# Differential attention: plain and transposed scores on 32-row tiles of TensorE that alternate, with the causal mask still one whole-array product per unit

## The chip, the cores and the metric

The kernel runs on one core of a Trainium2 chip. The metric is the device time of one execution in microseconds (us), the median over runs; lower is better. The names of the engines here: PE is TensorE (PEld are its weight loads), DVE is VectorE, ACT is ScalarE, POOL is GpSimd, SP is SyncE, which issues most of the DMAs.

## What is computed

The program is six layers over 16 sequences of 256 tokens with 128 features: a mixture of experts, a differential attention, the mixture of experts again, a quantized feed-forward layer, a linear attention and the feed-forward layer again. The change is in the differential attention alone. Cut to what matters:

```
q = (x @ Wq.T + bq).reshape(B, S, 16, 16)      # 16 heads, two branches of 8 each
k = (x @ Wk.T + bk).reshape(B, S, 16, 16)
q1, q2 = rope(q[..., :8]), rope(q[..., 8:])
k1, k2 = rope(k[..., :8]), rope(k[..., 8:])
a1 = softmax(mask(q1 @ k1.T / sqrt(8)))         # causal
a2 = softmax(mask(q2 @ k2.T / sqrt(8)))
out = (a1 - lam[head] * a2) @ v
out = rmsnorm_per_head(out) * head_norm_w * 0.8
x = x + out @ Wo.T + bo
```

So there are 32 score maps of 256 by 256 per sequence (16 heads, two branches), each with an inner dimension of 8.

## The kernel before, in words

**Packing.** The numbers of one map are held as 32 rows: 8 rows of the rounded q or k, 8 rows of the same again, 8 rows of the rounding rest, one row for the (negated) row maximum, and rows of zero. `q_pack` and `k_pack` hold 32 maps of 32 numbers; four maps together are one chunk of 128, so there are 8 chunks (`CH`). TensorE transposes the chunks, and ACT copies them out of PSUM as `qT`, `qmT` (the q with the maximum in it) and `kT`. Map m lies in chunk m // 4, in rows 32·(m % 4) to 32·(m % 4) + 31 of it.

**One map at a time with the whole array.** The products in the kernel before use all 128 rows. So that only one map of a chunk counts, `k_one` (L1496) holds four copies of `kT`; in copy r all rows but those of map r are zero. Two ACT instructions zero `k_one` at the start (L1797, one for each of its two halves), and for every sequence SP copies the rows of `kT` to it with 8 DMAs (L1645), each of which counts up `k_one_ready`.

**Three passes.** For each sequence there are plain scores (`scores`, L2168: queries on the partitions, so that DVE can take the maximum of each row along the free dimension, `maxima`, L1911), and transposed scores (`scores_T`, L2195: keys on the partitions, with the maximum already in the product; ACT takes the exponential, L1766, POOL zeroes the masked triangle, L1701). The product with v (`values`, L2212) follows. It runs on column tiles: 128 rows by 32 columns, four of them side by side, in f32.

**Units.** A sequence is cut into 24 units (`STEPS`) of 512 columns of PSUM. A unit of plain scores is first a product of the identity with the causal mask (L2183: 256 columns, for units 0 to 15; L2186: 512 columns, for units 16 to 23), over which then 2 products of 256 columns, or 4 of 128 columns, are accumulated (L2191). A unit of transposed scores is 2 products of 256 columns or 4 of 128 (L2208), without a mask. Plain scores go to the two banks of `s_ps`, transposed ones to the two banks of `st_ps`, by the parity of the unit; unit u of `scores` waits for the maximum of unit u - 2 (`max_ready`), unit u of `scores_T` for the exponential of unit u - 2 (`exp_ready`).

**The pipeline over sequences.** In turn `it` four sequences are in work: A (= it; normalisation, projection, rotation, packs), B (= it - 1; plain scores), C (= it - 2; transposed scores and the product with v) and D (= it - 3; the rest of the product with v, the norm, the output projection, and the routing of the next layer's tokens). Each engine runs a loop over u = 0 to 23, written out by hand, with the work of A, B, C and D put at chosen values of u; there are 19 turns. TensorE's order in a turn (`turn`, L2270) is: `scores(B, u)`, at u = 0 the transposes of the finished q pack (L2281), `scores_T(C, u)`, at even u the product with v (`values`), and then what else belongs to this u: the transposes of `oT` (L2334, u = 5 and 17), the projections (L2352, L2354, u = 7 and 10; the first product of each has an operand of 64 rows), transposes at u = 13 (L2361), the output projection at u = 15 (L2379, L2380), transposes of the packs (L2395, L2406, L2416, u = 15 and 19 to 22). DVE and ACT have the counterpart of this order: DVE takes `maxima(B, u)` first in each u, then the copy of `oT` (u = 3 and 14, L2109), the weighing of the output (u = 6 and 18, L1923 and L1926), the rotation (u = 8 and 11, L1952 and L1954) and the rest; ACT takes the exponential of `(C, u)` first, then among others the copy of `qmT` (u = 1, L1769) and the copy of the new v (u = 9 and 12, L1807). Each engine takes its instructions in this order, so one that waits holds up all behind it.

In this kernel a product with a 32-column result or a 64-row operand already changes how the array is divided; all plain and transposed scores use it whole:

```
for i in range(n):
    c, r = divmod(m0 + i, 4)
    last = nc.tensor.matmul(out[:, i * wd:(i + 1) * wd], qT[:, par, c, j * P:(j + 1) * P],
                            k_one[:, par, r, c, 0:wd], start=False, stop=True, ...)
```

Of the kernel before, what the change touches and what calls it, by code (L numbers as in the profile page):

```python
# [6 lines left out]
F32 = mybir.dt.float32  # L7
# [8 lines left out]
P = 128  # L16
# [1410 lines left out]
def diff_attention(nc, tag, x, ident, neghalf, made, later, ew, routed):  # L1427
# [32 lines left out]
    with ExitStack() as ctx:  # L1460
# [32 lines left out]
        kT = nm.sb("kT", [P, CH, S], F16)  # L1493


        k_one = nm.sb("k_one", [P, 2, 4, CH, S], F16)  # L1496
# [64 lines left out]
        k_one_ready = [nm.sem("k_one_ready_0"), nm.sem("k_one_ready_1")]  # L1561
# [60 lines left out]
        def unit(u):  # L1622

            half, k = divmod(u, HALF)
            if k < 4:
                return 1, 16 * half + 4 * k, 4
            return 0, 16 * half + 2 * (k - 4), 2

        @block.sync
        def _(sp):  # L1630
            sp.wait_ge(packs_ready, 6)

            def turn(A, B, C, D, par):
                if A is None:
                    return
                if below(A, 2) and A == 1:
                    sp.wait_ge(packs_ready, 7)
# [14 lines left out]
            for half in range(2):  # L1652
                sp.wait_ge(k_one_ready[half], NB * 64)
# [5 lines left out]
        def _(pool):  # L1659
# [19 lines left out]
            pool.wait_ge(packs_ready, 4)  # L1679
# [60 lines left out]
        def _(a):  # L1740
# [14 lines left out]
            def turn(A, B, C, D, par):  # L1755
                norms, routes, places, sends = groups(D)
                for u in range(STEPS):
# [34 lines left out]
                    if A is not None:  # L1792
# [15 lines left out]
                        if u in (12, 13):  # L1808
                            j = u - 12
                            a.wait_ge(rot_ready, A * 2 + j + 1)  # L1810
                            if j == 0:
                                if below(A, 1):
                                    a.wait_ge(packs_ready, 6)
                                else:
                                    a.wait_ge(packT_in_psum, A * 4)
# [8 lines left out]
                        if u == 15:  # L1824
                            a.wait_ge(packT_in_psum, A * 4 + 1)
                            if not below(A, 1):
                                for half in range(2):
                                    a.wait_ge(k_one_ready[half], A * 64)
# [1085 lines left out]
```

## Time and profile before

| | us |
|---|---|
| median of 3 runs | 1454.57 (1453.61 to 1457.39) |
| the profiled execution's own time | 1454.32 |
| span of its trace | 1452.4 |
| first and last plain score product (L2191), start | 318.4 and 881.9 |
| first and last transposed score product (L2208), start | 348.2 and 911.7 |

The span is the time between the first and the last instruction on record; 1.9 us of the execution's own time lie around it. The attention is the stretch from about 292 to 930 us, and its steady part, with A, B, C and D all in work, lies between about 380 and 850 us. In timelines a row merges consecutive instructions of one line: start, length, engine, line, what it writes and reads, how many; in square brackets stands the idle time of the engine before it and who ended it. Matmul lengths include the way through the array, so the distance from one start to the next tells what a product costs in a stream.

### The profile page before, as it was taken

The page shows a single profiled execution, that of the slowest core. Times are in us where ns is not written, and L with a number is a line of the kernel's source. Part 1 is how long each engine was busy: PE and PEld are TensorE (multiplying, and loading weights), DVE is VectorE, ACT ScalarE, POOL GpSimd, SP SyncE. Part 2 cuts the span into 40 slices and gives each one's busy share as a digit, 9 for nine tenths or more (in the row PEclk, how much of TensorE's full clock was granted, in tenths as well). Part 3 has the DMA queues.
Part 4 walks back from the last instruction along what each step waited for, and adds up shares of the span by engine and source line. Part 5 has one row for each costly group of instructions (what it writes and reads, how often), then busy time and mean ns, then how long its engine had stood idle before and what let it go on. Part 6 is the DMA issues. An engine that isn't in the chain of part 4 may idle for free. (4 is left out here: it accounts for less than half of the span.)

```text
span 1452.4 us, 32938 instructions
## 1 busy us (share of the span) xinstructions
PE 1146.4 (79%) x11758; PEld 858.6 (59%) x11805; DVE 980.1 (67%) x2602; ACT 724.2 (50%) x1311; POOL 861.5 (59%) x1033
## 2 busy tenths in 40 slices
PE   2556778458899999999999988578787396999878
PEld 1324566335666666666666665356566285777667
DVE  6555445367778788888887875376555683888773
ACT  4522333244666666666666675324344264444254
POOL 4764555423666667777777777624455320888852
PEclk9767999759999999999999998669998798999989
DMA  7113222100000011111111000322221300000001
GB/s 237 46 39 97 74 75 63 49 22 23 23 24 24 23 26 31 31 31 31 31 32 30 22 26 13 89 80 69 65 73 38 114 16 1 1 1 1 1 16 44
DMA packets 63884, 62.78 MB, mean 43 GB/s; under 512 B 10992, under 2 KB 53392, under 8 KB 63344
## 3 DMA queue, kind: packets, MB, share of 16 engines
q1 hardware_dynamic: 54288, 39.66, 10.2%
q0 software_dynamic: 9440, 21.02, 4.3%
q8 instruction: 99, 1.62, 0.5%
q14 instruction: 57, 0.47, 0.1%
HBM read 28.10 MB, written 24.17 MB: 36 GB/s over the span
## 5 line engine op out<-in xcount | busy, mean ns | idle before, releaser
L1915 DVE TENSOR_REDUCE diff_q_pack<-diff_s_ps 128x2 f16<-128x512 f32 (+1 forms) x384 | 261.9, 693 | 102.3 <-PE diff_s_ps L2191 99.8
L1766 ACT ACTIVATE diff_prob<-diff_st_ps 128x512 f32<-128x512 f32 x384 | 227.8, 601 | 181.3 <-PE diff_st_ps L2208 172.4
L1701 POOL TENSOR_SCALAR_AFFINE_SELECT diff_prob<-diff_prob 128x256 f32<-128x256 f32 (+1 forms) x384 | 186.2, 492 | 143.0 <-ACT diff_prob L1766 140.0
L423 POOL DMA_INDIRECT exp_ys<-moe_y_sb,moe_dest x156 | 157.6, 1010 | 176.2 <-ACT moe_y_sb L506 139.3
L2191 PE MATMUL diff_s_ps<-diff_k_one,diff_qT 128*128 128x128 f16 (+1 forms) x1024 | 150.3, 250 | 4.3 <-DVE diff_q_pack L1915 2.5
L2208 PE MATMUL diff_st_ps<-diff_qmT,diff_k_one 128*128 128x256 f16 (+1 forms) x1024 | 147.6, 247 | 0.3 <-ACT diff_prob L1766 0.2
L2231 PE MATMUL diff_ot_ps<-diff_prob,diff_v 128*32 128x128 f32 x3072 | 125.7, 282 | 16.7 <-DVE diff_oT L2109 10.2
L493 ACT ACTIVATE moe_act<-moe_g_ps 128x512 f32<-128x512 f32 x94 | 55.3, 588 | 117.6 <-remote 75.1
L499 ACT ACTIVATE moe_h_hi<-moe_h 128x512 f16<-128x512 f32 x94 | 59.2, 630 | 98.6 <-DVE moe_h L729 77.6
L1668 POOL TENSOR_TENSOR diff_rms<-diff_ms,all_neghalf 128x8 f32<-128x8 f32 x64 | 105.0, 1642 | 3.9 <-DVE diff_ms L1939 2.6
L2231 PEld LDWEIGHTS diff_ot_ps<-diff_prob,diff_v 128*32 128x32 f32 x3072 | 73.6, 110 | 52.2 <-POOL diff_prob L1701 25.5
L2191 PEld LDWEIGHTS diff_s_ps<-diff_k_one,diff_qT 128*128 128x128 f16 x1024 | 91.0, 99 | 20.3 <-issue 1.1
L710 DVE COPY moe_xgT<-moe_t_ps 128x512 f16<-128x512 f16 x78 | 32.9, 421 | 93.5 <-PE moe_t_ps L919 56.2
L729 DVE TENSOR_TENSOR moe_h<-moe_act,moe_u_ps 128x512 f32<-128x512 f32 x94 | 64.1, 682 | 39.2 <-PE moe_u_ps L937 16.1
L2532 POOL TENSOR_TENSOR lin_y<-lin_state,lin_qT 128x512 f32<-128x512 f32 x64 | 81.9, 1280 | 11.8 <-DVE lin_state L2675 9.6
L406 POOL DMA_INDIRECT exp_xs<-moe_xh,exp_rows x64 | 67.5, 1055 | 34.8 <-issue 18.2
L2208 PEld LDWEIGHTS diff_st_ps<-diff_qmT,diff_k_one 128*128 128x128 f16 x1024 | 82.9, 98 | 8.8 <-ACT diff_prob L1766 2.0
L2675 DVE TENSOR_TENSOR_SCAN lin_state<-lin_lam_ps,lin_kv 128x512 f32<-128x512 f32 x64 | 77.5, 1219 | 9.9 <-POOL lin_kv L2519 7.9
L937 PE MATMUL moe_g_ps<-moe_xgT,exp_up_hi 128*128 128x256 f16 x312 | 61.6, 293 | 24.4 <-DVE moe_xgT L710 23.8
L2746 PEld LDWEIGHTS lin_o_ps<-last_lin_wo,lin_y 128*128 128x128 f32 x512 | 64.8, 191 | 21.8 <-POOL lin_y L2532 18.5
L2183 PE MATMUL diff_s_ps<-diff_mask,diff_ident_bf 128*128 128x256 bf16 x256 | 72.2, 282 | 6.1 <-DVE diff_q_pack L1915 4.3
L2746 PE MATMUL lin_o_ps<-last_lin_wo,lin_y 128*128 128x128 f32 x512 | 70.2, 280 | 8.6 <-POOL lin_y L2532 8.0
(390 smaller groups left out, 3165.4 us busy)
## 6 DMA issues: line engine op xcount, KB each, us to landing
moe_xg<-exp_xs SPq DMA_DIRECT2D x78, 130.0 KB
diff_k_one<-diff_kT SPq DMA_DIRECT2D x128, 64.0 KB, 2.0
diff_yg<-exp_ys SPq DMA_DIRECT2D x14, 256.0 KB
ffn_yg<-exp_ys SPq DMA_DIRECT2D x6, 512.0 KB, 5.8
exp_ys<-moe_y_sb,moe_dest POOLq DMA_INDIRECT x156
all_x<-in_x SPq DMA_DIRECT2D x4, 512.0 KB, 5.0
moe_up<-in_w SPq DMA_DIRECT2D x16, 128.0 KB, 3.7
out<-all_x SPq DMA_DIRECT2D x8, 256.0 KB, 2.3
```

The costliest lines, as they stand in the source:

```text
L423: nc.gpsimd.indirect_dma_start(out=ew.ys, out_offset=bass.IndirectOffsetOnAxis(ap=dest[:, s, j:j + 1], axis=0), in_=y_sb[:, s % YR, j], in ...
L1668: nc.gpsimd.tensor_tensor(rms[:, j, heads], ms[:, j, heads], neghalf[:, 0:8], ALU.pow).then_inc(rms_ready, 1)
L1701: nc.gpsimd.affine_select(out=pr, in_=pr, compare_op=ALU.is_ge, fill=0.0, base=0, pattern=[[0, n], [1, P]], channel_multiplier=-1).then_in ...
L1766: nc.scalar.activation(prob[:, u % RING], st_ps[:, u % 2], ACT.Exp, scale=SCALE).then_inc(exp_ready, 1)
L1915: nc.vector.tensor_reduce(q_pack[:, par, j, m0:m0 + n, 3 * HD], s_ps[:, u % 2].rearrange("p (m k) -> p m k", m=n), op=ALU.max, axis=AX.X, ...
L2183: nc.tensor.matmul(out.rearrange("p (m k) -> p m k", k=P)[:, 1::2], ident_bf[:], mask[:, 0:2], start=True, stop=False, skip_group_check=True)
L2191: last = nc.tensor.matmul(out[:, i * wd:(i + 1) * wd], qT[:, par, c, j * P:(j + 1) * P], k_one[:, par, r, c, 0:wd], start=False, stop=True ...
L2208: last = nc.tensor.matmul(st_ps[:, u % 2, i * wd:(i + 1) * wd], k_one[:, par, r, c, key * P:(key + 1) * P], qmT[:, par, c, q0:q0 + wd], st ...
L2231: last = nc.tensor.matmul(ot_ps[32 * r:32 * r + 32, c // 2, col:col + P], v[:, par, key, (m0 + i) // 2], src, start=bool(key) and c % 2 == ...
L2532: nc.gpsimd.tensor_tensor(y[:, f % RING], state[:, f % STATES], qT[:, b], ALU.mult).then_inc(y_ready, 1)
L2675: nc.vector.tensor_tensor_scan(state[:, f % STATES], lam_ps[:, b], kv[:, f % RING], 0.0, ALU.mult, ALU.add).then_inc(state_ready, 1)
L2746: last = nc.tensor.matmul(o_ps[:, b, t * P:(t + 1) * P], y[:, f % RING, t * P:(t + 1) * P], wo[:, f], start=(f == 0 and t == 0), stop=(f = ...
```

## The change

Plain and transposed scores no longer use the whole array with a zero-padded `k_one`; each product uses only the 32 rows of its map (`rows = slice(32 * r, 32 * r + 32)` in both operands). `k_one`, its zeroing, its DMAs and its semaphores go away; `kT` gets two halves by parity. So that the maps of one unit all lie in the same 32 rows and those of the transposed unit in others, the units take other maps: unit u of the transposed scores takes maps with r = u % 4 (`unit`), unit u of the plain scores maps with r = (u + 2) % 4 (`score_unit`). `products` issues the unit's mask, then waits for the exponential, and then plain and transposed products in alternation (by quarters of a unit: with 2 and 2 it is s0, T0, s1, T1; with 2 and 4: s0, T0, T1, s1, T2, T3). The two semaphore counts stand at the end. At u = 0 the plain products come first and alone, since the transposes of the q pack stand between. The maximum is written with a step of 4 maps. In `values` the loops are reordered so that four consecutive products still write four different column tiles. The host permutes Wq, Wk and their biases by branch.

```diff
-        kT = nm.sb("kT", [P, CH, S], F16)
-        k_one = nm.sb("k_one", [P, 2, 4, CH, S], F16)
+        kT = nm.sb("kT", [P, 2, CH, S], F16)
...
             if k < 4:
-                return 1, 16 * half + 4 * k, 4
-            return 0, 16 * half + 2 * (k - 4), 2
+                return 1, 16 * half + k, 4
+            return 0, 16 * half + (k - 4) // 4 * 8 + k % 4, 2
+
+        def score_unit(u):
+            r = (u + 2) % 4
+            if u < 16:
+                return 1, u // 4 * 8 + r, 2
+            return 0, (u - 16) // 4 * 16 + r, 4
...
         @block.sync
-                for half in range(2):
-                    wait_apart(sp, packT_ready, A * 4 + (4 if half else 1), made)
-                    if C is not None:
-                        wait_apart(sp, st_ready, C * STEPS + HALF * (half + 1), made)
-                    for r in range(4):
-                        rows, ch = slice(32 * r, 32 * r + 32), slice(4 * half, 4 * half + 4)
-                        sp.dma_start(k_one[rows, par, r, ch], kT[rows, ch]).then_inc(k_one_ready[half], 16)
+                wait_apart(sp, packT_ready, A * 4 + 4, made)
                 if ew and A + 2 < NB:
...
         @block.scalar
-                        if u == 4 and below(A, 2):
-                            nc.scalar.activation(k_one[:, par].rearrange("p r c s -> p (r c s)").bitcast(F32), zeros(2 * CH * S),
-                                                 ACT.Copy, scale=0.0).then_inc(packs_ready, 1)
...
-                            if not below(A, 1):
-                                for half in range(2):
-                                    a.wait_ge(k_one_ready[half], A * 64)
-                            nc.scalar.activation(kT[:, 0:4], ...)
+                            nc.scalar.activation(kT[:, par, 0:4], ...)
...
         @block.tensor
-            def scores(B, u, par):
...
-            def scores_T(C, u, par):
...
+            def products(B, C, u, par):
+                if B is not None:
+                    if not (below(B, 1) and u < 2):
+                        pe.wait_ge(max_ready, B * STEPS + u - 1)
+                    if u == 0:
+                        pe.wait_ge(packT_ready, B * 4 + 3)
+                    if u == 8:
+                        pe.wait_ge(packT_ready, B * 4 + 4)
+                    j, s0, sn = score_unit(u)
+                    sw = 512 // sn
+                    if j:
+                        nc.tensor.matmul(s_ps[:, u % 2].rearrange("p (m k) -> p m k", k=P)[:, 1::2], ident_bf[:], mask[:, 0:2], ...)
+                    else:
+                        nc.tensor.matmul(s_ps[:, u % 2], ident_bf[:], mask[:].rearrange("p a b -> p (a b)"), ...)
+                if C is not None:
+                    if not (below(C, 1) and u < 2):
+                        pe.wait_ge(exp_ready, C * STEPS + u - 1)
...
+                def score(i):
+                    c, r = divmod(s0 + 4 * i, 4)
+                    rows = slice(32 * r, 32 * r + 32)
+                    return nc.tensor.matmul(s_ps[:, u % 2, i * sw:(i + 1) * sw], qT[rows, 1 - par, c, j * P:(j + 1) * P],
+                                            kT[rows, 1 - par, c, 0:sw], start=False, stop=True, skip_group_check=True), rows
+                def score_T(i):
+                    c, r = divmod(t0 + 4 * i, 4)
+                    rows = slice(32 * r, 32 * r + 32)
+                    q0 = P if key else 0
+                    return nc.tensor.matmul(st_ps[:, u % 2, i * tw:(i + 1) * tw], kT[rows, par, c, key * P:(key + 1) * P],
+                                            qmT[rows, par, c, q0:q0 + tw], start=True, stop=True)
+                for quarter in range(4):
+                    if B is not None and quarter * sn % 4 == 0:
+                        last, rows = score(quarter * sn // 4)
+                    if C is not None and quarter * tn % 4 == 0:
+                        last_T = score_T(quarter * tn // 4)
+                if B is not None:
+                    last.then_inc(s_ready, 1)
+                if C is not None:
+                    last_T.then_inc(st_ready, 1)
...
                 for u in range(STEPS):
-                    if B is not None:
-                        scores(B, u, 1 - par)
+                    if u == 0:
+                        products(B, None, u, par)
                     if C is not None:
...
-                        scores_T(C, u, par)
+                    products(B if u else None, C, u, par)
```

## Rows read from the trace of the kernel before

**Rows 1.** The page: span, busy time, two of the costliest groups, the DMAs to `k_one`

```profile
span 1452.4 us, 32938 instructions
...
PE 1146.4 (79%) x11758; PEld 858.6 (59%) x11805; DVE 980.1 (67%) x2602; ACT 724.2 (50%) x1311; POOL 861.5 (59%) x1033
...
L1915 DVE TENSOR_REDUCE diff_q_pack<-diff_s_ps 128x2 f16<-128x512 f32 (+1 forms) x384 | 261.9, 693 | 102.3 <-PE diff_s_ps L2191 99.8
...
L2191 PE MATMUL diff_s_ps<-diff_k_one,diff_qT 128*128 128x128 f16 (+1 forms) x1024 | 150.3, 250 | 4.3 <-DVE diff_q_pack L1915 2.5
...
diff_k_one<-diff_kT SPq DMA_DIRECT2D x128, 64.0 KB, 2.0
```

**Rows 2.** Windows: busy of PE, PEld, DVE, ACT, POOL; PEclk; DMA; GB/s

```profile
318.00:326.00 8.00, 6.77 (x28) 3.33 (x28) 5.80 (x11) 4.38 (x3) 0.00 (x0) 0.50 0.26 68
...
450.00:850.00 400.00, 369.07 (x4848) 267.44 (x4881) 330.78 (x818) 267.58 (x474) 300.06 (x437) 1.00 0.11 29
...
885.00:912.00 27.00, 20.99 (x277) 13.74 (x269) 9.16 (x26) 16.93 (x32) 22.62 (x32) 0.81 0.04 14
```

**Rows 3.** The instructions of L1769, one per turn: their first and last start

```profile
L1769 ACT ACTIVATE diff_qmT<-diff_m_ps x16: 1018/1018/1019, 349.7 to 885.1; 128x1024 f16<-128x1024 f16 x16
```

**Rows 4.** Waits from 450 to 850 us: total, times, longest

```profile
DVE diff_q_pack L1915 <- PE diff_s_ps L2191: 62.0, 76, 1.7
...
PE diff_ot_ps L2231 <- DVE diff_oT L2109: 8.1, 11, 1.0
```

**Rows 5.** Timeline of PE from 604 to 640 us

```profile
606.57 0.35 PE L2352 MATMUL diff_m_ps<-diff_bias_rows,diff_two_ones 64*128 64x256 f32 x1 [0.15 <-DVE diff_weighted L1926]
...
608.42 0.28 PE L2183 MATMUL diff_s_ps<-diff_mask,diff_ident_bf 128*128 128x256 bf16 x1
608.54 0.38 PE L2191 MATMUL diff_s_ps<-diff_k_one,diff_qT 128*128 128x256 f16 x2
608.76 0.38 PE L2208 MATMUL diff_st_ps<-diff_qmT,diff_k_one 128*128 128x256 f16 x2
609.07 0.65 PE L2231 MATMUL diff_ot_ps<-diff_prob,diff_v 128*32 128x128 f32 x16
609.65 0.28 PE L2183 MATMUL diff_s_ps<-diff_mask,diff_ident_bf 128*128 128x256 bf16 x1
609.77 0.38 PE L2191 MATMUL diff_s_ps<-diff_k_one,diff_qT 128*128 128x256 f16 x2
...
611.42 0.38 PE L2352 MATMUL diff_m_ps<-diff_bias_rows,diff_two_ones 64*128 64x256 f32 x1
...
612.07 0.28 PE L2354 MATMUL diff_m_ps<-diff_wqkv_hi,diff_xT_lo 128*128 128x256 f32 x1
612.28 0.44 PE L2352 MATMUL diff_m_ps<-diff_bias_rows,diff_two_ones 64*128 64x384 f32 x1
...
616.26 0.41 PE L2361 MATMUL diff_m_ps<-all_ident,diff_osq 128*128 128x128 f32 x2 [0.47 <-DVE diff_by_sin L1954]
...
622.83 1.07 PE L2334 MATMUL diff_m_ps<-all_ident,diff_oT 128*128 128x128 f32 x8
623.73 0.38 PE L2186 MATMUL diff_s_ps<-diff_mask,diff_ident_bf 128*128 128x512 bf16 x1
623.95 0.39 PE L2191 MATMUL diff_s_ps<-diff_k_one,diff_qT 128*128 128x128 f16 x4
...
632.51 0.62 PE L2281 MATMUL diff_m_ps<-diff_ident_h,diff_q_pack 128*128 128x128 f16 x8 [0.25 <-DVE diff_q_pack L1915]
```

**Rows 6.** Timeline of DVE from 601 to 620 us, unit 6

```profile
605.01 0.70 DVE L1915 TENSOR_REDUCE diff_q_pack<-diff_s_ps 128x2 f16<-128x512 f32 x1 [0.65 <-PE diff_s_ps L2191]
...
606.00 0.42 DVE L1926 TENSOR_TENSOR diff_weighted<-diff_m_ps,diff_inv 128x256 f32<-128x256 f32 x1
```

**Rows 7.** Timeline of ACT from 610 to 619 us, unit 9

```profile
610.95 0.28 ACT L1807 ACTIVATE diff_v_new<-diff_m_ps 128x128 f32<-128x128 f32 x1
```

**Rows 8.** Timeline of PE from 316 to 322 us: the first plain scores

```profile
318.27 0.37 PE L2183 MATMUL diff_s_ps<-diff_mask,diff_ident_bf 128*128 128x256 bf16 x1 [0.84 <-DMA diff_k_one<-diff_kT]
```

**Rows 9.** Timeline of ACT from 292 to 300.5 us: the first zeroing

```profile
296.30 3.61 ACT L1797 ACTIVATE diff_k_one<-all_neghalf 128x4096 f32<-128x4096 f32 x1
```

More of the change, by code:

```diff
@@ L1651, in _ @@
             turns(sp, turn)
-            for half in range(2):
-                sp.wait_ge(k_one_ready[half], NB * 64)
             if routed:
@@ L1812, in turn @@
                                 if below(A, 1):
-                                    a.wait_ge(packs_ready, 6)
+                                    a.wait_ge(packs_ready, 5)
                                 else:
@@ L1825, in turn @@
                             a.wait_ge(packT_in_psum, A * 4 + 1)
-                            if not below(A, 1):
-                                for half in range(2):
-                                    a.wait_ge(k_one_ready[half], A * 64)
-                            nc.scalar.activation(kT[:, 0:4], m16[0].rearrange("p (c q) -> p c q", q=S),
+                            nc.scalar.activation(kT[:, par, 0:4], m16[0].rearrange("p (c q) -> p c q", q=S),
                                                  ACT.Copy).then_inc(packT_ready, 1)
@@ L2167, in _ @@
         def _(pe):
-            def scores(B, u, par):
-                if below(B, 1) and u == 0:
-                    pe.wait_ge(prepared, 3)
-                if not (below(B, 1) and u < 2):
-                    pe.wait_ge(max_ready, B * STEPS + u - 1)
-                if u == 0:
-                    pe.wait_ge(packT_ready, B * 4 + 3)
-                    pe.wait_ge(k_one_ready[0], B * 64 + 64)
-                if u == 8:
-                    pe.wait_ge(k_one_ready[1], B * 64 + 64)
-                out = s_ps[:, u % 2]
-                j, m0, n = (1, 2 * u, 2) if u < 16 else (0, 4 * (u - 16), 4)
-                if j:
-                    nc.tensor.matmul(out.rearrange("p (m k) -> p m k", k=P)[:, 1::2], ident_bf[:], mask[:, 0:2], start=True, stop=False,
-                                     skip_group_check=True)
-                else:
-                    nc.tensor.matmul(out, ident_bf[:], mask[:].rearrange("p a b -> p (a b)"), start=True, stop=False,
-                                     skip_group_check=True)
-                wd = 512 // n
-                for i in range(n):
-                    c, r = divmod(m0 + i, 4)
-                    last = nc.tensor.matmul(out[:, i * wd:(i + 1) * wd], qT[:, par, c, j * P:(j + 1) * P],
-                                            k_one[:, par, r, c, 0:wd], start=False, stop=True, skip_group_check=True)
-                last.then_inc(s_ready, 1)
@@ L2222, in values @@
                 key = unit(u)[0]
+                n = unit(u)[2]
                 for part in ((1,) if key else (1, 0)):
-                    for w in (u, u + 1):
-                        _, m0, n = unit(w)
-                        pr = prob[:, w % RING].rearrange("p (m q) -> p m q", m=n)
-                        for i in range(n):
-                            c, r = divmod((m0 + i) % 16, 4)
-                            col = (c % 2) * S + part * P
-                            src = pr[:, i, 0:P] if key else pr[:, i, part * P:(part + 1) * P]
-                            last = nc.tensor.matmul(ot_ps[32 * r:32 * r + 32, c // 2, col:col + P],
-                                                    v[:, par, key, (m0 + i) // 2], src,
-                                                    start=bool(key) and c % 2 == 0, stop=not key, skip_group_check=True)
+                    for two in range(n // 2):
+                        for w in (u, u + 1):
+                            m0 = unit(w)[1]
+                            pr = prob[:, w % RING].rearrange("p (m q) -> p m q", m=n)
+                            for i in (2 * two, 2 * two + 1):
+                                m = m0 + 4 * i
+                                c, r = divmod(m % 16, 4)
+                                rows = slice(64 * (r % 2) + 32 * (c % 2), 64 * (r % 2) + 32 * (c % 2) + 32)
+                                col = r // 2 * S + part * P
+                                src = pr[:, i, 0:P] if key else pr[:, i, part * P:(part + 1) * P]
+                                last = nc.tensor.matmul(ot_ps[rows, c // 2, col:col + P], v[:, par, key, m // 8 * 4 + r], src,
+                                                        start=bool(key) and r < 2, stop=not key, skip_group_check=True)
                 last.then_inc(pv_done, 1)
```

44 lines of the change are left out of this document (21 added, 23 removed).

## The prediction

> **What bounds the kernel now.** I read the page first: a span of 1452.4 us, PE busy 79% of it and DVE 67% [rows 1]. A busy share over six layers says little, so I took the windows. From 450 to 850 us, where the attention is in its steady state, PE is busy 92% (369.07 of 400 us), DVE 83%, POOL 75%, ACT 67%, and the granted clock is 1.00, the upper level of 2.4 GHz [rows 2]. A turn takes (885.1 - 349.7) / 15 = 35.7 us [rows 3].
>
> PE comes first but isn't alone. The waits show DVE waiting 62.0 us in 400 for plain scores, and PE in its turn waiting for DVE, 8.1 us for the copy of `oT` alone [rows 4]. The timeline shows both kinds of stretch [rows 5]. Between 608.42 and 609.65 us starts follow each other with no wait named. Before 606.57, 616.26 and 632.51 PE sits idle until DVE has weighed, rotated or taken a maximum. So time saved on PE comes out only where PE is behind, and in the other places it matters how early PE delivers to DVE. That is the question of this change.
>
> **Prices, from starts in the timeline [rows 5].** A 256-column score product costs 0.11 us (608.54 to 608.76 is two), a 256-column mask 0.12 behind a change of layout, a 512-column mask 0.22 (623.73 to 623.95). So in a unit of before the plain scores end 0.34 us after the mask's start and the transposed ones 0.56 (0.44 and 0.66 with the large mask).
>
> A change of layout: the last 256-column score product starts at 608.87 and is through by 608.98; the column-tile products begin at 609.07, 0.09 later. The other way, 16 of them in four groups of 0.11 and a first load of 0.03 make 0.47, but the mask begins after 0.58, 0.11 later. From whole array to a 64-row operand: 612.07 + 0.11, then 612.28, 0.10 later. Three kinds of change, one price: about 0.10, and 0.01 more because the first weights can't be loaded ahead. I take 0.11 for entering 32-row tiles and for leaving them to the whole array; no row shows 32 rows, the 64-row one is nearest. The Trainium skill (TensorEngine Tiling (Array Packing), Key Properties) says that changing the tiling mode drains the engine. The trace agrees with 0.10 us in three places; were it not so, the sum would be that of the "no drain" rival.
>
> Side by side: 16 column-tile products of 128 f32 columns take 0.58 with the change of layout, while 8 f32 products of 128 columns on the whole array take 0.90 (622.83 to 623.73), so 0.03 against 0.11 each. Tiles do overlap. That two row tiles with results in different banks do so too is taken over from this; the bounds are 0.11 for a pair (full overlap, my value) and 0.22 (none).
>
> **The unit after.** Mask 0.11, change 0.11, two pairs 0.22, offset 0.01: plain and transposed both end at 0.45 (0.56 with the large mask). So in every unit **the transposed scores come 0.11 earlier and the plain ones 0.11 later**. Then, if `values` follows (even u), its change of layout was there before: PE gains 0.11. If whole-array work follows (odd u), the change is new: 0.11 against 0.11, nothing. Units 7 and 15, which a 64-row product follows, gain 0.11. Unit 0 has no partner: its mask needs a change in, the transposes a change out, the transposed products a change in: it loses 0.33. The sum for PE as a stream is 13 x 0.11 - 0.33 = 1.10 us a turn, gained.
>
> **Where it meets DVE.** I follow the shift against before through one turn, from unit 23 on. (1) The transposes of unit 0 wait, at 632.51, for the maximum of unit 23 [rows 5]; its scores are 0.11 late: +0.11. PE's own loss in unit 0 is in this wait's shade. (2) The change before the transposed products of unit 0 adds 0.11, their lead in unit 1 takes 0.11 back for ACT's exponential and its copy of `qmT`, on which unit 2 ends: +0.11. (3) Unit 4's `values` waits for DVE's copy of `oT` (0.74 us a turn, 8.1 / 11 [rows 4]), which DVE has queued behind the maximum of unit 3: +0.22. (4) Unit 7's projection waits for the weighing at 606.00 to 606.42, behind the maximum of unit 6, for which DVE waited 0.65 [rows 5, 6]: +0.33. (5) The maximum of unit 8 also waits for PE, the first rotation stands behind it, and ACT's copy of v behind that. It would be +0.44; but the copy ends at 611.23 [rows 7] and the second projection starts at 611.42 [rows 5], some 0.15 to 0.2 of slack: +0.25. (6) The transposes of unit 13 wait for the rotation behind the maximum of unit 11: +0.36. From there to unit 17 DVE and ACT work through a queue that starts with that rotation, which carries the shift on. (7) The transposes of unit 19 wait for the weighing behind the maximum of unit 18: +0.47. (8) Units 20 and 21 hand transposed scores to ACT, which copies `qT` behind the exponentials; each lead takes 0.11 back: +0.25 at the end. In between PE's gains in the even units only lengthen the next wait.
>
> So a turn gets **0.25 us longer**, where the stream alone would get 1.10 shorter. With 14 such turns: +3.5 us.
>
> **What goes away.** The 128 DMAs of 64 KB [rows 1] are off the path except once: the first plain scores, at 318.27, waited 0.84 for them [rows 8]. With them gone PE waits for its own last transposes, about 1.0 us earlier: -1.0. What is late next is the pace of turn 1, where PE runs at the lower clock (0.50 from 318 to 326 us, the 1.2 GHz level [rows 2]). The mask and products then take twice as long while DVE waits, and the change adds about 0.2 to each pair of the eight first units: +0.7, estimated. The two zeroings take 3.61 us of ACT each [rows 9]; I cost them at nothing, since DVE's preparation of the packs lies beside the first and ACT has no urgent work during the second. If either were on the path, that is a gain, 7.2 us at most. SP's fetch for the next sequence no longer stands behind 8 DMAs; nothing is late on it now. The strided write of the maxima is 2 or 4 numbers of an instruction of 693 ns [rows 1] that reads 512: nothing. The host's permutation is outside the measured time. `values` keeps four column tiles in a row, the same number of products. In the turn without A the waits (4) to (8) mostly fall away and PE's gain counts: -0.5. The last turns have no plain scores and no masks, and PE is busy 21.0 of 27 us there [rows 2]: 0.
>
> Sum: +3.5 - 1.0 + 0.7 - 0.5 = +2.7 us on a profiled execution of 1454.3 us, which stands 0.25 us under the median of 1454.57. That gives **1457 us**; its own range is 1451 to 1464.
>
> A difference of 0.3% (4.4 us) is about what a measurement of this kernel can tell from none.
>
> **Rivals.**
> *PE is the bound and the waits give way* (chance 0.22). If the waits have slack that I don't see, the stream's 1.10 us come out in 15 turns: -16.5, 1438 us. For it: 92% busy PE [rows 2]. Against: six waits of PE for DVE in a turn.
> *No drain between whole-array products and row tiles* (0.05). Then plain scores aren't late and a unit ends 0.21 earlier, 5 us a turn for PE; DVE, busy 83%, would stop it about half way: -37, 1417 us. Against: the 64-row operand pays.
> *Weights of a row tile load slowly* (0.11). The f16 weights of the whole array show 0.01 behind a change. Were it some 0.10, as if nothing of a load were hidden, plain scores would be 0.2 late in each unit and transposed ones nearly without a lead: about 1.3 us a turn over 15 turns, 1474 us. It decides where the load takes longer than a pair, 0.11.
> *No overlap of the two row tiles* (0.10). The four products take 0.44 again, the plain ones end 0.2 late, even units lose 0.1, odd ones 0.2, unit 0 0.3: 12 x 0.3 + 0.3 = 3.9 a turn, +58, 1512 us. This is the change not doing what it says. For it: no row of before has two row tiles. Against: column tiles overlap. The Trainium skill (TensorE: Matmul & The Clock Gate, Measured speedup vs the span model) gives 3.07 times for four row tiles; no run here shows it yet.
> *The clock falls* (0.04). From 885 to 912 us PE is still busy 78% but the clock averages 0.81 [rows 2]; products on a quarter of the rows could bring that into steady turns. Each us of PE work at the lower level costs another; with one tenth of 15 turns of 33 us it is +50, 1504 us.
>
> **How the numbers follow.** The forecast has 0.48: 0.03 of it faster, 0.33 within 0.3%, 0.12 slower. Faster: 0.22 + 0.05 + 0.03 = 0.30. Same: 0.33. Slower: 0.12 + 0.11 + 0.10 + 0.04 = 0.37. The range takes in the forecast, most of the first rival and of the slow weights: 1434 to 1476 us, and leaves out no drain, no overlap and the clock.
>
> **What would show it.** In the new trace: from the mask's start to the first row-tile product 0.22 to 0.23 us (0.32 if weights load slowly, 0.11 without a drain). Starts of s0 and T0 within 0.02 us, s1 0.11 behind s0 (0.22 without overlap). DVE's wait for plain scores at least the 62.0 us of before in 400, and PE's waits for DVE longer; the L1769 counterpart every 35.9 us (34.6 for the first rival). First plain scores 1 us earlier. A PEclk of 1.00 in the steady part. I am wrong if the turn gets shorter although the plain scores come later; then the waits for DVE were not chains from late scores.

## The result, and the profile after

The changed kernel takes 1515.52 us in the median (1500.53 to 1524.09, 10 runs) against 1454.74 us for the kernel before: a ratio of 1.041 with a 95% interval of 1.0374 to 1.0447. It is slower by some 60 us. The profile is of an execution of 1522.81 us, 7 us over the median; its span is 68.5 us longer than the one before (1520.9 against 1452.4).

The page of the changed kernel; the two rows in the middle show, in 40 equal slices of the span, the busy share of PE and the clock that was granted to it, both in tenths:

```profile
span 1520.9 us, 32776 instructions
...
PE 1194.8 (79%) x11758; PEld 827.7 (54%) x11805; DVE 980.4 (64%) x2602; ACT 718.5 (47%) x1309; POOL 864.2 (57%) x1033
...
PE   3556777279889889898889888758777487899878
...
PEclk9767999555898898879985997768899789899989
...
L1898 DVE TENSOR_REDUCE diff_q_pack<-diff_s_ps 128x2 f16<-128x512 f32 (+1 forms) x384 | 263.0, 693 | 167.9 <-PE diff_s_ps L2183 166.0
```

The page looks like that of before [rows 1]: PE busy 79% again, DVE's 384 maxima as long as they were. What differs is DVE's idle time before plain scores, 166.0 us instead of 99.8, and the clock: 5 in the slices where the attention begins, and dips to 7, 8 and 5 where the kernel before had the upper level throughout.

The windows say it plainly (length, then busy time of PE, PEld, DVE, ACT, POOL, the granted clock, DMA share and GB/s):

```profile
316.00:355.00 39.00, 34.79 (x157) 16.53 (x158) 22.75 (x45) 9.27 (x13) 4.99 (x6) 0.50 0.03 8
600.00:630.00 30.00, 25.50 (x357) 16.23 (x361) 24.90 (x60) 17.31 (x31) 23.31 (x34) 1.00 0.04 11
640.00:665.00 25.00, 24.86 (x176) 14.07 (x175) 15.48 (x35) 10.44 (x23) 16.62 (x24) 0.50 0.02 7
```

From 316 to 355 us, in the first turn, the clock is 0.50 (1.2 GHz). From 600 to 630 us it is 1.00 (2.4 GHz); in part of the next turn it is 0.50 again. Two whole turns with the same work on PE (441 products each) compare like this:

```profile
634.40:680.80 46.40, 43.66 (x441) 26.08 (x441) 31.39 (x78) 25.02 (x46) 28.65 (x41) 0.67 0.05 14
718.40:754.83 36.43, 31.59 (x441) 19.54 (x441) 30.12 (x78) 24.87 (x47) 28.61 (x41) 1.00 0.06 17
```

The first has a clock of 0.67 and takes 10 us more. PE is busy 94% of it, against 87% in the second: the lower level lengthens PE's work by more than the turn, and the waits give way in part. Over the steady stretch of 400 us the clock averages 0.86 (next fence), where before had 1.00 [rows 2]: some 28% of the time at the lower level.

```profile
450.00:850.00 400.00, 356.93 (x4377) 221.28 (x4398) 297.15 (x727) 243.86 (x428) 268.42 (x392) 0.86 0.04 13
```

At the upper level the unit looks as forecast. The timeline of PE, which answers to 608.42 to 609.77 of [rows 5]:

```profile
607.63 0.28 PE L2165 MATMUL diff_s_ps<-diff_mask,diff_ident_bf 128*128 128x256 bf16 x1
607.84 0.28 PE L2183 MATMUL diff_s_ps<-diff_kT,diff_qT 32*128 32x256 f16 x1
607.85 0.28 PE L2190 MATMUL diff_st_ps<-diff_qmT,diff_kT 32*128 32x256 f16 x1
607.96 0.27 PE L2183 MATMUL diff_s_ps<-diff_kT,diff_qT 32*128 32x256 f16 x1
607.97 0.27 PE L2190 MATMUL diff_st_ps<-diff_qmT,diff_kT 32*128 32x256 f16 x1
608.16 0.28 PE L2165 MATMUL diff_s_ps<-diff_mask,diff_ident_bf 128*128 128x256 bf16 x1
608.38 0.28 PE L2183 MATMUL diff_s_ps<-diff_kT,diff_qT 32*128 32x256 f16 x1
```

From mask to first row-tile product 0.21 us (0.22 forecast), plain and transposed product of a pair 0.01 apart, the next pair 0.12 later, the next mask 0.19 after that. A unit takes 0.53 us, where the kernel before had 0.56. So the tiles do overlap and weights load quickly. Beside the 0.11 us of the product itself, the change into row tiles costs 0.10 and the change out of them 0.08.

A turn at the upper clock can be compared directly. These are the starts of ACT's copy of `qmT` in two turns of the changed kernel, and below in two turns with the same routing work in the kernel before:

```profile
718.40 1.02 ACT L1759 ACTIVATE diff_qmT<-diff_m_ps 128x1024 f16<-128x1024 f16 x1
...
754.83 1.02 ACT L1759 ACTIVATE diff_qmT<-diff_m_ps 128x1024 f16<-128x1024 f16 x1
```

```profile
599.07 1.02 ACT L1769 ACTIVATE diff_qmT<-diff_m_ps 128x1024 f16<-128x1024 f16 x1
...
635.12 1.02 ACT L1769 ACTIVATE diff_qmT<-diff_m_ps 128x1024 f16<-128x1024 f16 x1
```

36.43 us against 36.05: even with the clock up the turn is 0.38 longer (the 64-row kernel below shows the same in every turn). Over all turns the mean is 39.6 us, from the same copy's first and last start, against 35.7 [rows 3]:

```profile
L1759 ACT ACTIVATE diff_qmT<-diff_m_ps x16: 1017/1017/1018, 357.6 to 952.1; 128x1024 f16<-128x1024 f16 x16
```

And the start of the pipeline, when only plain scores run, from the first mask (316.3) to the first transposed product:

```profile
L2190 PE MATMUL diff_st_ps<-diff_qmT,diff_kT x1024: 214/268/417, 355.6 to 980.0; 32*128 32x256 f16 x86, 32*128 32x128 f16 x85
```

That is 39.3 us, where the kernel before needed 29.9 (318.3 to 348.2). **Where the 68.5 us of longer span are:** 9.4 in this first turn; 60.9 between first and last transposed product (624.4 against 563.5), of which 15 x 0.38 = 5.7 are the longer turn at the upper clock, and the remaining 55 go with the lower clock. The first mask starts 2.0 us earlier, and 0.2 are added behind the last transposed product.

The waits from 450 to 850 us, the counterpart of [rows 4]:

```profile
DVE diff_q_pack L1898 <- PE diff_s_ps L2183: 95.6, 91, 4.4
...
PE diff_ot_ps L2226 <- DVE diff_oT L2092: 9.8, 10, 1.2
```

DVE waits 95.6 us instead of 62.0, and one wait of PE for the copy of `oT` is 0.98 us long instead of 0.74. Both hold the effect of the clock too.

### The profile page after: what moved, and what is told of

It reads as the page before. It is cut to its first block and busy times, and to the rows that moved or that the text cites. A ratio compares the mean times of both kernels' runs of the same rounds, so it can differ in the third digit from the quotient of the medians.

```text
span 1520.9 us, 32776 instructions
## 1 busy us (share of the span) xinstructions
PE 1194.8 (79%) x11758; PEld 827.7 (54%) x11805; DVE 980.4 (64%) x2602; ACT 718.5 (47%) x1309; POOL 864.2 (57%) x1033
## 5 line engine op out<-in xcount | busy, mean ns | idle before, releaser
L1898 DVE TENSOR_REDUCE diff_q_pack<-diff_s_ps 128x2 f16<-128x512 f32 (+1 forms) x384 | 263.0, 693 | 167.9 <-PE diff_s_ps L2183 166.0
L1691 POOL TENSOR_SCALAR_AFFINE_SELECT diff_prob<-diff_prob 128x256 f32<-128x256 f32 (+1 forms) x384 | 189.8, 499 | 201.3 <-ACT diff_prob L1756 199.5
L2183 PE MATMUL diff_s_ps<-diff_kT,diff_qT 32*128 32x128 f16 (+1 forms) x1024 | 169.6, 271 | 11.3 <-issue 5.3
L2190 PE MATMUL diff_st_ps<-diff_qmT,diff_kT 32*128 32x256 f16 (+1 forms) x1024 | 164.3, 267 | 0.2
L2226 PE MATMUL diff_ot_ps<-diff_prob,diff_v 128*32 128x128 f32 x3072 | 139.7, 306 | 19.4 <-DVE diff_oT L2092 13.5
L2226 PEld LDWEIGHTS diff_ot_ps<-diff_prob,diff_v 128*32 128x32 f32 x3072 | 80.6, 118 | 54.1 <-POOL diff_prob L1691 24.8
L2183 PEld LDWEIGHTS diff_s_ps<-diff_kT,diff_qT 32*128 32x128 f16 x1024 | 60.7, 98 | 82.6 <-issue 51.9
L2165 PE MATMUL diff_s_ps<-diff_mask,diff_ident_bf 128*128 128x256 bf16 x256 | 79.5, 311 | 3.0 <-DVE diff_q_pack L1898 2.3
L990 PE MATMUL moe_o_ps<-exp_down_hi,moe_h_hi 128*128 x312 | 65.2, 231 | 9.2 <-ACT moe_y_sb L506 5.7
```

What stands on the lines that cost most here:

```text
L1691: nc.gpsimd.affine_select(out=pr, in_=pr, compare_op=ALU.is_ge, fill=0.0, base=0, pattern=[[0, n], [1, P]], channel_multiplier=-1).then_in ...
L1898: nc.vector.tensor_reduce(q_pack[:, par, j, m0:m0 + 4 * n - 3:4, 3 * HD], s_ps[:, u % 2].rearrange("p (m k) -> p m k", m=n), op=ALU.max, a ...
L2165: nc.tensor.matmul(s_ps[:, u % 2].rearrange("p (m k) -> p m k", k=P)[:, 1::2], ident_bf[:], mask[:, 0:2], start=True, stop=False, skip_gro ...
L2183: return nc.tensor.matmul(s_ps[:, u % 2, i * sw:(i + 1) * sw], qT[rows, 1 - par, c, j * P:(j + 1) * P], kT[rows, 1 - par, c, 0:sw], start= ...
L2190: return nc.tensor.matmul(st_ps[:, u % 2, i * tw:(i + 1) * tw], kT[rows, par, c, key * P:(key + 1) * P], qmT[rows, par, c, q0:q0 + tw], st ...
L2226: last = nc.tensor.matmul(ot_ps[rows, c // 2, col:col + P], v[:, par, key, m // 8 * 4 + r], src, start=bool(key) and r < 2, stop=not key, ...
```

## The experiments

The question was what lowers the clock and what the change costs apart from it. The theory called "rows": products on 32 rows put less of the array to work, and the chip then grants less. Rivals: the overlapped pairs leave PE streaming for a shorter part of the time; or the changes of layout do it. Ratios are against the kernel before on the same chip, with 95% intervals. A mean turn is (last minus first start of the `qmT` copy) / 15. The chips differ in the total, hardly in the turn: experiment g, on another chip than the profile before, has 35.71 us where that has 35.69.

**a_same_rows: no overlap, the same 32 rows for both products of a unit**

```diff
-            r = (u + 2) % 4
+            r = u % 4
```

> The changed kernel, but plain and transposed products of a unit lie in the same 32 rows, so that no two can overlap. The four products of a unit then take 0.44 us again instead of 0.22. Theory 'rows': the chip lowers the clock since 32-row products put few rows of the array to work; then the time at the lower clock stays at 200 us or more of the attention (220 in the changed kernel, 25 in the kernel before), and the time is 1560 us or more. Rival 'streaming time': the clock fell because the overlapped pairs leave PE streaming for a shorter part of each turn; then, with as much streaming as in the kernel before, the time at the lower clock goes back to some 25 to 60 us, and the time is that of the no-overlap rival of the prediction, 1505 to 1520 us.

Measured: 1860.67 us, 1.2848 (1.2798 to 1.2898). In the windows PE is busy for all of the 400 us, and the clock is at the lower level for all of them:

```profile
450.00:850.00 400.00, 400.00 (x2785) 235.06 (x2783) 193.74 (x450) 159.43 (x266) 159.85 (x238) 0.50 0.02 7
```

Its timeline shows one 32-row product after the other, each 0.21 us:

```profile
614.13 0.42 PE L2183 MATMUL diff_s_ps<-diff_kT,diff_qT 32*128 32x256 f16 x1
614.34 0.42 PE L2190 MATMUL diff_st_ps<-diff_qmT,diff_kT 32*128 32x256 f16 x1
```

The kernel before has as many products of the same column counts in each turn, on 128 rows, at 1.00. That rules out "streaming time": PE is busy without a break here, and the clock never rises in the steady part. It speaks for rows. "1560 or more" was expected, and the floor was far under what came: the turn is 62.8 us.

**h_before_drains: changes of layout with whole-array work**

```diff
+                nc.tensor.matmul(out[:, 0:1], qT[0:32, par, 0, 0:P], k_one[0:32, par, 0, 0, 0:1], start=True, stop=True)
                 j, m0, n = ...      # in short; the mask follows and overwrites it
```

> The kernel before with one product of 32 rows and one column put in front of each mask (the mask overwrites it): two more changes of layout a unit, little work of its own, the large products as before. Price of a change 0.11 us: 0.25 us a unit at even units and as much at odd ones, less 0.11 where a change was there before, up to 4.5 us a turn, 1495 to 1515 us on a chip where before takes 1444 to 1454. Theory 'rows': the clock stays at 1.00 in the steady part. Rival 'changes of layout': the clock falls there as in the changed kernel and the time is over 1530 us.

Measured: 1492.90 us, 1.0275 (1.0252 to 1.0298), a little under the forecast. The timeline has the tiny product, 0.11 us later the mask, and the steady window a clock of 1.00:

```profile
609.48 0.17 PE L2180 MATMUL diff_s_ps<-diff_k_one,diff_qT 32*128 32x1 f16 x1
609.59 0.39 PE L2187 MATMUL diff_s_ps<-diff_mask,diff_ident_bf 128*128 128x512 bf16 x1
```

```profile
450.00:850.00 400.00, 382.80 (x4812) 271.48 (x4846) 311.36 (x761) 252.38 (x441) 278.31 (x408) 1.00 0.11 28
```

So changes of layout cost their time and don't bring the clock down in the steady part. The first turn is another matter. From first mask to first transposed product, in the kernel before, in h and in the 64-row kernel i below:

```profile
318.30:348.20 29.90, 22.94 (x155) 14.18 (x158) 22.59 (x45) 11.61 (x14) 4.99 (x6) 0.76 0.11 28
317.60:353.70 36.10, 31.91 (x181) 18.25 (x184) 22.85 (x46) 11.75 (x13) 5.00 (x6) 0.57 0.10 23
311.70:348.20 36.50, 32.80 (x158) 15.31 (x158) 23.04 (x46) 10.21 (x14) 4.99 (x6) 0.56 0.09 23
```

There the changes of layout go with a clock of 0.57 and 6.2 us more even where all large products use the whole array. So rows are not the whole story of the clock in that turn.

**i_rows64: the same structure with 64 rows for each product.** k lies in two zero-padded copies, so that 32 of the 64 rows of this operand are zeros; plain and transposed products run in different halves of the array, and the DMAs and a zeroing half as long are back:

```diff
+        k_one = nm.sb("k_one", [P, 2, 2, CH, S], F16)
-                    rows = slice(32 * r, 32 * r + 32)
+                    rows = slice(64 * (r // 2), 64 * (r // 2) + 64)
-                                            kT[rows, 1 - par, c, 0:sw], ...
+                                            k_one[rows, 1 - par, r % 2, c, 0:sw], ...
```

> The changed kernel with 64 rows for each product instead of 32: k lies in two zero-padded copies, plain and transposed products of a unit in different halves of the array, so pairs overlap as in the changed kernel and changes of layout are the same; the zeroing (half as long) and the 8 DMAs a sequence are back. Theory 'rows': with twice the rows at work in each pair the clock is up in the steady part or nearly so, and the time is that of the warm turns of the changed kernel, 0.4 us a turn over before: before + 4 to + 10 us. Rival: overlap as such or the changes of layout bring the clock down, whatever the rows; then 100 us or more of the attention are at the lower clock and the time is before + 30 us or more.

Measured: 1458.84 us against 1442.23, 1.0118 (1.0097 to 1.0139): +17 us, over the +4 to +10 of the theory but far from the changed kernel. Clock and structure:

```profile
450.00:850.00 400.00, 349.37 (x4807) 214.20 (x4806) 322.24 (x804) 264.06 (x469) 298.80 (x432) 1.00 0.11 29
```

```profile
611.11 0.28 PE L2207 MATMUL diff_s_ps<-diff_k_one,diff_qT 64*128 64x256 f16 x1
611.11 0.28 PE L2214 MATMUL diff_st_ps<-diff_qmT,diff_k_one 64*128 64x256 f16 x1
```

The same overlap, the same changes of layout, PE busy 87% as in the changed kernel's turn at the upper clock (31.59 of 36.43 us), and the clock stays up. The number of rows is the one thing that differs on PE, and the rows added to one operand are zeros. The DMAs for `k_one` are back too (29 GB/s instead of 13), but they don't hold the clock: c below has none of them (14 GB/s) and 1.00. This is the experiment that settles the cause in the steady part. It also splits the time: from first to last transposed product 569.6 us, 6.1 over the kernel before, which fits the 15 x 0.38 of the changed kernel's turns at the upper clock. Its 15 turns take 540.7 us, 53.8 less than those of the changed kernel, which fits the 55 us put down to the lower clock. The first turn is 36.5 us (311.7 to 348.2), 6.6 over before. The two add up to less than 17, since the profiled execution of i, 1453.49 us, is 5 us under its median. The row with the first and last transposed product of i:

```profile
L2214 PE MATMUL diff_st_ps<-diff_qmT,diff_k_one x1024: 215/269/418, 348.2 to 917.8; 64*128 64x256 f16 x86, 64*128 64x128 f16 x85
```

**c_after_mask_twice and d_before_mask_twice: more whole-array work**

```diff
+for _ in range(2):
     nc.tensor.matmul(s_ps[:, u % 2]..., ident_bf[:], mask..., start=True, stop=False, ...)
```

> The changed kernel with every mask product issued twice (the second overwrites the first): 0.11 or 0.21 us more of whole-array work a unit, 3.4 us a turn. Theory of the clock (whichever cause): with more whole-array work the lower clock gets rarer, from 220 us to under 100 us, so that the added 3.4 us a turn (51 us) are paid back in part: 1515 to 1535 us. Rival, the clock has nothing to do with the work on the array: 220 us stay and the time is about 1565 us.

> The kernel before with every mask product issued twice: 3.4 us more PE work a turn at the upper clock. If PE is the bound at all units: +51 us, 1505 us. If the waits for DVE took part of it: +25 to +45 us. Its distance to the same edit of the changed kernel is what the change costs with the clock mostly up: 0.3 to 0.6 us a turn, 5 to 9 us, by the theory of the clock.

Measured: c 1486.02 us, 1.0292 (1.0266 to 1.0318), better than the 1515 to 1535 expected; d 1474.11 us, 1.0209 (1.0183 to 1.0235), +30 us, inside the +25 to +45. With useless work added to each of its units the changed kernel gets *faster*, 1.029 instead of 1.041, with the clock back in the steady part. (By itself c could not tell rows from busy share: PE is busy 93% here.)

```profile
450.00:850.00 400.00, 370.76 (x4895) 215.06 (x4894) 311.28 (x769) 255.87 (x444) 279.47 (x408) 1.00 0.05 14
```

The mean turns of c and d are nearly equal, 37.74 and 37.71 us. What is left between them, 12 us, is mostly the first turn: from first mask to first transposed product 40.7 us (311.6 to 352.3) in c and 31.8 (313.0 to 344.8) in d. That is over the 5 to 9 us expected. d costs less than the 51 us of a PE that is the bound everywhere: 2.0 of 3.4 us a turn, so some 40% of the added PE time replaces waits.

**b_alternate_whole: late plain scores alone.** The kernel before with the order s0, T0, s1, T1 on the whole array (the wait for the exponential ahead of s0):

```diff
# in short, not the code itself
-                for i in range(n): plain(i);  s_ready
-                for i in range(n): transposed(i);  st_ready
+                wait(exp_ready);  alternate plain and transposed by quarters
```

> The kernel before, whole array and k_one, but plain and transposed products of a unit alternate as in the changed kernel (0.11 us later end of the plain scores, the same end of the transposed ones, no change of layout, same work). Theory of the chain: late plain scores reach PE again through DVE at units 0, 4, 7, 10, 13 and 19; a turn gets 0.3 to 0.5 us longer, 1459 to 1463 us, at a granted clock of 1.00 in the steady part. Rival: lateness of plain scores is hidden, 1453 to 1457 us.

Measured: 1452.97 against 1444.19 us, 1.006 (1.0038 to 1.0081), +9 us. No work was added; plain scores end 0.11 us later and stand behind the wait for the exponential. The wait of DVE for them grows to 69.6 us from 62.0 in 400 us, and the turn to 36.4 us from 35.7, 0.7 more where 0.3 to 0.5 were expected. Late plain scores do lengthen the turn, as the prediction has it; which of the two made them late, b alone doesn't tell.

**g_layout_whole: new order of maps, reordered `values`, permuted weights, whole-array products**

> The kernel before with the new order of maps in both units, the reordered values and the permuted weights, but whole-array products on k_one as before. The theory gives this part nothing: within 0.3% of before. Rival: the new order of the column tiles costs; then the 12 pairs a turn each show it, over 0.3%.

The edit takes `unit`, `score_unit`, the strided maximum, the loops of `values` and `by_branch` from the diff and nothing else. Measured: 0.9998 (0.9983 to 1.0014). This part is free, as forecast.

**k_rows64_plain_first and l_rows64_wait_behind: is it the new coupling?** In the changed order the plain products stand behind the wait for ACT's exponential; the waits of the 64-row kernel show it:

```profile
PEld diff_s_ps L2207 <- ACT diff_prob L1773: 8.8, 37, 0.3
```

```diff
 # in short, not the code itself
 # k                                  # l
+s0, s1                               +s0
 wait(exp_ready)                       wait(exp_ready)
+T0, T1                               +T0, s1, T1
```

> The 64-row kernel, but all plain products of a unit come first and the wait for the exponential and the transposed products behind them (s0, s1, wait, T0, T1 instead of wait, s0, T0, s1, T1). Theory: part of the warm turn's 0.4 us over before is the new coupling, plain scores that wait for ACT's exponential (8.8 us in 400, 0.8 a turn, in the 64-row kernel); without it the turn is 0.2 to 0.5 us shorter than 36.45 and 37.60, at a clock of 1.00. Rival: the lateness behind the change of layout is all of it; then the turn keeps its length or gets longer, since only one transposed product still overlaps.

> The 64-row kernel with the wait for the exponential between s0 and T0; the alternation stays. s1 still stands behind that wait, so the theory of the coupling expects little: 0 to 0.2 us a turn shorter than 36.45 and 37.60. More than that would mean that the late start of the first weight load, not the end of the plain scores, was what cost.

Measured: 1.0093 (1.0074 to 1.0112) and 1.0106 (1.0076 to 1.0135), against 1.0118 (1.0097 to 1.0139) for i; mean turns 36.02 and 36.08 against 36.05 us. The wait disappears from the list and the turn doesn't move. The theory of the coupling, which expected 0.2 to 0.5 us from k, falls: removing these 0.8 us of waits a turn gained nothing.

**e_before_no_mask, f_after_no_mask, j_rows64_no_mask: without the mask product.** The causal mask is left out of the plain scores, so the row maximum is over all keys; the transposed scores are still masked after the exponential, so that the output is the reference's as long as the larger maximum does not push the exponentials under the range of f32.

```diff
-                    mask product(s)
-    ... k..., start=False, stop=True, ...
+    ... k..., start=True, stop=True, ...
```

> The kernel before without the causal mask in the plain scores: the row maximum is then taken over all keys, also the masked ones, while the transposed scores are masked after the exponential as before. 0.12 to 0.22 us less whole-array work a unit, 3.4 us a turn. By the theory that the first masks doubled gave 30 us (2.0 a turn of 3.4 put in), taking them away gives 1.0 to 2.4 us a turn, 1410 to 1430 us against 1444 of before on that chip; the clock stays up. Rival: DVE becomes the bound and the gain is under 10 us.

> The changed kernel without the causal mask: no change of layout between mask and products, plain and transposed scores are each out at least 0.1 us earlier than in the kernel before. Theory 'rows': with hardly any whole-array work left beside the 32-row products the clock stays at the lower level through most of the attention, and the time is far over that of the changed kernel, 1600 us or more. Rival: it is the changes of layout that keep the clock down; then without two of three of them the clock is up and the time is 1400 to 1430 us, under the same edit of the kernel before.

> The same with 64 rows, without the causal mask in the plain scores (the row maximum is then over all keys). If the clock holds: every unit 0.2 us shorter than whole-array products without a mask and plain scores no longer late, so a turn of 33 to 34.5 us where the kernel before without mask has 34.9 and 35.6, 1410 to 1425 us where before takes 1452. If the clock falls, since no whole-array mask is left: 1450 us or more.

Measured: e 1433.79 us, 0.9863 (0.9837 to 0.9888); f 1502.35 us, 1.0361 (1.0324 to 1.0399); j 1443.69 us, 1.0008 (0.9995 to 1.0022). e gains 1.4 us a turn, inside the 1.0 to 2.4 expected; j's turn is 35.5 us, outside the 33 to 34.5 expected with the clock up. In f, with one or two changes of layout less in each unit and no mask to compute, the clock still isn't held:

```profile
450.00:850.00 400.00, 342.72 (x4337) 224.59 (x4334) 307.42 (x765) 250.33 (x444) 281.56 (x405) 0.78 0.05 14
```

The 1600 us forecast for f was too much: the clock averages 0.78, not 0.50. j, with 64 rows, has 0.95, e 1.00. j has the shortest PE work of all and loses to e. Its clock and its longer waits for DVE (14.3 us for the copy of `oT`, 10.6 in e) go with that; how much each takes was not measured. PE is busy only 79% in j and 87% in e, so j's clock can't be put down to rows alone. **e is faster than both kernels**, by 1.4%, at the price named above.

## Why the prediction was wrong

- **The step that failed** is the clock: the sum keeps the steady turns at the 1.00 of [rows 2], with nothing added for a lower one, and the rival "the clock falls" got 0.04. I took 1.00 as a property of the stretch. With 32-row products the clock averages 0.86 in the steady stretch, and that costs 55 of the 68.5 us. How busy PE is does not decide it: the 32-row turn at the upper clock and the 64-row kernel are both busy 87%, and a shows 100% busy at 0.50. The rows in use count too (i). The trace of before had PE busy 85% at 0.50 from 318 to 326 us [rows 2]; that could warn that a busy share does not fix the level, but says nothing of rows, since those products use the whole array. The rival named the mechanism but mis-sized it: a tenth of the work at the lower level for 50 us. In fact some 28% of the time was spent there. By the rival's own price, half of the 624 us x 0.28 = 175 us would be lost, 88 us; 55 were, since PE's waits give way (94% busy at 0.67, 87% at 1.00).
- **The rival "no overlap"** gave 1512 us and so nearly the measured time, by luck: the pairs overlap within 0.01 us, and a, which has no overlap, took 1860.67 us, since the clock stays down.
- **Prices.** Mask to row tile 0.21 (0.22 forecast), pair 0.12 (0.11), change out of row tiles 0.08 (0.11): right, or nearly. No drain and slow weights: both refuted by the timeline.
- **The chain over DVE** was right in kind: PE's gain of 1.10 a turn as a stream does not come out, and the turn at the upper clock is 0.38 longer, 0.25 forecast. b shows late plain scores with no gain of PE beside them (+9 us); i shows the sum without the clock (+6.1 between first and last transposed product). Which of the eight steps is short by 0.13 in all was not measured.
- **The first turn** was mis-sized: +0.7 us forecast, with 1.0 gained by the missing DMAs; it took 9.4 more. In the kernel before the clock is up from 326 to 336 us within this turn and averages 0.76 over all of it; with 32 rows it stays at 0.50 through 355 us. With 64 rows the turn is still 6.6 longer than before, and in h, with whole-array products, 6.2, both at 0.56 to 0.57: most of the 9.4 comes with the changes of layout and the clock that goes with them, not with 32 rows. The prediction took this turn to run at the lower clock before and after, from the row of 318 to 326 us, and so had no term for a clock that stays down longer. These are the later rows of before:

```profile
326.00:336.00 10.00, 6.55 (x37) 3.98 (x36) 6.58 (x14) 1.42 (x4) 2.36 (x2) 1.00 0.00 1
336.00:343.00 7.00, 4.82 (x30) 3.17 (x32) 5.52 (x12) 2.34 (x4) 1.90 (x4) 0.52 0.06 14
```

- **The order of maps, `values`, the permutation, the strided maximum:** nothing, as forecast (g).
- **The DMAs and the zeroing** were not tested alone, since g keeps both. The first mask starts 2.0 us earlier, 1.0 forecast; but over all the traces the first plain score starts anywhere from 312 to 322 us, in kernels with and without these DMAs, so the term is neither confirmed nor refuted.
- The Trainium skill (TensorEngine Tiling (Array Packing), Key Properties) says that a change of tiling mode drains the engine; the traces agree, with 0.10 us into 32-row tiles and 0.08 out of them. The Trainium skill's advice for small inner dimensions (TensorE: Matmul & The Clock Gate, Why this matters for your kernels) is to put products on different row tiles so that they run at the same time. They do here, at 0.01 us between starts. What that gains is used up by the changes of layout and the late plain scores even at a clock of 1.00 (i, +17 us), and the lower clock comes on top.

Left open: how much of the array must be at work to hold the upper level. The runs give an order (one 32-row product at a time 0.50; pairs of 32 rows 0.86, 0.78 without the mask; pairs of 64 rows 1.00, 0.95 without the mask; whole array 1.00), not a limit. The two without the mask also have PE busy for less of the time (86% and 79%).

## What to carry to other kernels

Before you replace whole-array products by row tiles, ask what the granted clock rests on: zero rows that "waste" the array may be what holds 2.4 GHz. Here a version with padding to 64 rows (ratio 1.012), or even with a useless whole-array product (1.029), beat the lean one (1.041), though neither beat the kernel before. A change of the array's division cost about 0.1 us each way, so one whole-array product between row tiles ate nearly what two overlapped pairs gave (0.22 us). And when two engines hand work to and fro, lateness at the hand-over costs although no work is added: here 0.11 us in nearly every unit cost 0.6%.

## What the runs showed of the hardware that was not expected

- PE busy 100% of 400 us by the profile, and the clock at the lower of its two levels the whole time (a_same_rows, 32 rows at a time).
- The same 441 products run one turn at 1.00 in 36.43 us and another at a mean of 0.67 in 46.40 us (the two turns of the changed kernel above). Its times spread over 1500.53 to 1524.09 us; these two executions have mean clocks of 0.864 and 0.843.
- Adding an estimated 3.4 us of PE work (16 masks of 0.11 us and 8 of 0.21) to each turn of the changed kernel made it faster, from a ratio of 1.041 to 1.029.
- In the first turn, whole-array products with more changes of layout between them (a one-column product on 32 rows before each mask) went with a clock of 0.57 instead of 0.76 (h); in the steady part the same kernel had 1.00.
- Two row tiles with results in different PSUM banks start within 0.01 us of each other, and f16 weights of a 32-row tile hold up their product by no more than those of the whole array: it starts 0.21 us after the mask, of which 0.11 is the mask and 0.10 the change of layout.
